# All 235 groups of a graph's count table built in the feature stage instead of 151 there and 84 in the edge pass

## What was changed

All 235 groups are built in the feature stage, seven or eight to a block (`BLOCK_W`), and none in the edge pass. They go through four PSUM banks instead of two and four f16 buffers instead of two. The zeros of `h_tab`, one store of 4160 KB at the stage's start before, are written in eight parts between the blocks' group stores. The first loads of `x` come after the groups of blocks 24 and 26. ScalarE now copies a quarter's groups before that quarter's features, not after them. TensorE begins the edge pass when all groups have been copied out.

```diff
-W1, W2 = NREAL - 2 * SUBS, 2
-BLOCK_W = [6 if b == 0 else 5 for b in range(NBLK)]
+BLOCK_W = [NREAL * (b + 1) // NBLK - NREAL * b // NBLK for b in range(NBLK)]
-BBS = (4, 5)
+BBS = (4, 5, 6, 7)
+KEPT_W = 4
...
-            pe.wait_ge(built.evicted, evicted)
+            wait_past(pe, built.evicted, w + 1 - len(BBS))
...
-            act.wait_ge(s_stored[par], seq * 16 + 16)
-            act.activation(counts[:, par, :], PS[:, bank, :], ACT.Copy).then_inc(built.evicted, 1)
+            wait_past(act, s_stored[w % KEPT_W], w // KEPT_W * 16)
+            act.activation(counts[:, w % KEPT_W, :], PS[:, BBS[w % len(BBS)], :], ACT.Copy).then_inc(built.evicted, 1)
...
@@ scalar, feature stage
                         q, slot = 4 * b + cc, cc % 2
+                        for _ in range(BLOCK_W[b] // 4 + (cc < BLOCK_W[b] % 4)):
+                            window_act(act, w)
+                            w += 1
                         act.wait_ge(s_fm, q + 1)
...
-                        for _ in range(BLOCK_W[b] // 4 + (cc < BLOCK_W[b] % 4)):
-                            window_act(act, w, w % 2, w // 2, BBS[w % 2])
-                            w += 1
@@ tensor, edge step
-                    for k in range(W2):
-                        w = window_no(i, j, k)
-                        window_pe(pe, w, window_pair(i, j, k)[0], BBS[0], w + 2)
...
                 pe.wait_ge(s_fe, 2 * 4 * NBLK)
+                pe.wait_ge(built.evicted, NREAL)
@@ vector, edge step
-                    w = window_no(i, j, 0)
-                    los = tile_starts(dve, w, W2)
-                    shift_codes(dve, w, los)
...
-                    window_dve(dve, w, window_pair(i, j, 0)[0], 0, los[0])
                     if not last:
                         scale(*nxt)
-                    window_dve(dve, window_no(i, j, 1), window_pair(i, j, 1)[0], 1, los[1])
@@ sync
-                sp.dma_start(h_tab.rearrange("(b p) f -> p b f", p=P), outs[:, 0:1, :].to_broadcast([P, NP // P, RW])
-                             ).then_inc(s_hz, 16)
...
+                for b in range(NBLK):
+                    for _ in range(BLOCK_W[b]):
+                        window_sp(sp, w)
+                        w += 1
+                    if b < NC * 3 and b % 3 == 1:
+                        at_row = b // 3 * CW
+                        sp.dma_start(h_tab[at_row:at_row + CW, :].rearrange("(b p) f -> p b f", p=P),
+                                     outs[:, 0:1, :].to_broadcast([P, 4, RW])).then_inc(s_hz, 16)
+                    if b in (24, 26):
+                        load_x((b - 24) // 2)
```

More of the change, by code:

```diff
@@ L64 @@
 NTW = NBLK * P // WK
-W1, W2 = NREAL - 2 * SUBS, 2
-BLOCK_W = [6 if b == 0 else 5 for b in range(NBLK)]
-NWIN = W1 + W2 * TURNS_SORTED * G
-ROWS = NWIN * WK
+BLOCK_W = [NREAL * (b + 1) // NBLK - NREAL * b // NBLK for b in range(NBLK)]
+ROWS = NTW * WK
 TILES, TILES_SORTED = -(-E // P), -(-(E + ADDED * N) // (4 * P)) * 4
@@ L159, in gnn_kernel @@
         work = sb("work", [P, WLEN])
-        side = sb("side", [P, 4096])
+        side = sb("side", [P, 4608])
         stg = sb("stg", [P, 9216])
@@ L187, in gnn_kernel @@
         thr = sb("thr", [1, SUBS])
-        win_f = sb("win_f", [P, NWIN])
+        win_f = sb("win_f", [P, NTW])
         rel = sb("rel", [P, 8, DEPTH])
-        lo_i = sb("lo_i", [1, NWIN], I32)
+        lo_i = sb("lo_i", [1, NTW], I32)
         past_i = sb("past_i", [1, NTW + 1], I32)
@@ L194, in gnn_kernel @@
         other = side[:, 512:2560].bitcast(F16).rearrange("p (s n) -> p s n", s=RING)
-        counts = side[:, 2560:3072].bitcast(F16).rearrange("p (s n) -> p s n", s=2)
+        counts = side[:, 2560:3584].bitcast(F16).rearrange("p (s n) -> p s n", s=KEPT_W)
         held = {}
@@ L215, in gnn_kernel @@
         s_rel = nc.alloc_semaphore("codes_shifted")
-        s_stored = [nc.alloc_semaphore(f"window_stored{i}") for i in range(2)]
+        s_stored = [nc.alloc_semaphore(f"window_stored{i}") for i in range(KEPT_W)]
         def shift_codes(dve, first, los):
@@ L224, in shift_codes, with window_dve @@
                                   ALU.subtract).then_inc(s_rel, 1)
-        def window_dve(dve, w, par, k, lo):
+        def window_dve(dve, w, k, lo):
             dve.wait_ge(s_rel, w + 1)
@@ L231, in window_dve @@
             for j in range(DEPTH):
-                s = par * DEPTH + j
+                s = (w * DEPTH + j) % RING
                 dve.tensor_scalar(code[:, s, :], iota_c[:, 0:P], rel[:, k, j:j + 1], None, ALU.is_equal)
@@ L235, in window_dve, with window_pe, window_act, window_sp @@
                                   ).then_inc(built.pair, 1)
-        def window_pe(pe, w, par, bank, evicted):
-            pe.wait_ge(built.evicted, evicted)
+        def window_pe(pe, w):
+            wait_past(pe, built.evicted, w + 1 - len(BBS))
             for j in range(DEPTH):
-                s = par * DEPTH + j
+                s = (w * DEPTH + j) % RING
                 pe.wait_ge(built.pair, w * DEPTH + (j + 2))
-                pe.matmul(PS[:, bank, :], code[:, s, :], other[:, s, :], start=(j == 0), stop=(j == DEPTH - 1)
+                pe.matmul(PS[:, BBS[w % len(BBS)], :], code[:, s, :], other[:, s, :], start=(j == 0), stop=(j == DEPTH - 1)
                           ).then_inc(built.free, 1)
-        def window_act(act, w, par, seq, bank):
+        def window_act(act, w):
             act.wait_ge(built.free, w * DEPTH + (DEPTH + RING))
-            act.wait_ge(s_stored[par], seq * 16 + 16)
-            act.activation(counts[:, par, :], PS[:, bank, :], ACT.Copy).then_inc(built.evicted, 1)
[L254 to L260, removed]
+            wait_past(act, s_stored[w % KEPT_W], w // KEPT_W * 16)
+            act.activation(counts[:, w % KEPT_W, :], PS[:, BBS[w % len(BBS)], :], ACT.Copy).then_inc(built.evicted, 1)
+        def window_sp(sp, w):
+            sp.wait_ge(built.evicted, w + 1)
+            sp.dma_start(a_tab[w * P:(w + 1) * P, :], counts[:, w % KEPT_W, :]).then_inc(s_stored[w % KEPT_W], 16)
         def when(eng, flag):
@@ L290, in gnn_kernel @@
         s_ld, s_xl, s_at = [nc.alloc_semaphore(a) for a in ("vectors_loaded", "all_x_loaded", "weights_in")]
-        lists_i = stg[:, 5000:5000 + CQ + NWIN].bitcast(I32)
+        lists_i = stg[:, 5000:5000 + CQ + NTW].bitcast(I32)
         prod = [stg[:, 4096 + 2048 * i:4096 + 2048 * (i + 1)] for i in range(2)]
@@ L335, in _ @@
                 pool.iota(lists_i[:, 0:CQ], pattern=[[1, CQ]], base=0, channel_multiplier=0).then_inc(s_io, 1)
-                pool.iota(lists_i[:, CQ:], pattern=[[P, NWIN]], base=0, channel_multiplier=0).then_inc(s_io, 1)
+                pool.iota(lists_i[:, CQ:], pattern=[[P, NTW]], base=0, channel_multiplier=0).then_inc(s_io, 1)
                 for a, v in zip((key, dstm, srcr, typr), (N - 1, -1, PADSRC, 0)):
@@ L957, in gnn_kernel @@
         x_first, mid, h0, hn_b = [stg[:, 3840 + 1024 * i:4864 + 1024 * i] for i in range(4)]
-        xb = [x_first, side[:, 3072:4096]]
+        xb = [x_first, side[:, 3584:4608]]
         hin = stg[:, 7936:7936 + 4 * RW].rearrange("p (b f) -> p b f", b=4)
@@ L1020, in after @@
             return i + (j + d) // G, (j + d) % G
[L1022 to L1028, removed]
         def inside(i, j):
@@ L1106, in _ @@
                 act.wait_ge(s_in, 7)
-                for slot in range(2):
-                    act.sem_inc(s_stored[slot], 16)
                 w = 0
@@ L1165, in step @@
                     keep(i, j)
-                    for k in range(W2):
[L1167 to L1171, removed]
+                    if not last:
+                        act.wait_ge(s_ex, num(*nxt, 1, 2))
+                        for half in range(2):
+                            scale(*nxt, 1, half)
                 def turned(c):
@@ L1220, in _ @@
                         for _ in range(BLOCK_W[b] // 4 + (cc < BLOCK_W[b] % 4)):
-                            window_pe(pe, w, w % 2, BBS[w % 2], w + 1)
+                            window_pe(pe, w)
                             w += 1
@@ L1360, in _ @@
                 dve.sem_inc(built.pair, 1)
-                dve.sem_inc(built.evicted, 2)
                 dve.sem_inc(s_gat, NQT)
@@ L1372, in _ @@
                     for k in range(many):
-                        window_dve(dve, w + k, (w + k) % 2, k, los[k])
+                        window_dve(dve, w + k, k, los[k])
                     w += many
@@ L1534, in _ @@
                 sp.wait_ge(s_in, 7)
-                sp.dma_start(h_tab.rearrange("(b p) f -> p b f", p=P), outs[:, 0:1, :].to_broadcast([P, NP // P, RW])
-                             ).then_inc(s_hz, 16)
-                sp.dma_start(a_tab[NREAL * P:NTW * P, :].rearrange("(w p) c -> p w c", p=P),
-                             outs[:, 0:1, 0:CQ // 2].bitcast(F16).to_broadcast([P, NTW - NREAL, CQ])).then_inc(s_hz, 16)
                 sp.dma_start(feat_tab[PADSRC * R:PADSRC * R + 1, :], pad_row[:, :]).then_inc(s_pr, 16)
@@ L1548, in load_x @@
```

(19 more changed lines are left out.)

## The computation

```python
h = relu(layernorm(x))
feat_all = einsum('ni,rhid->rnhd', h, conv_weights)        # every node under every relation
e = leaky_relu(el + er); ex = exp(e - segment_max(e)[dst])
x = x + segment_sum(ex / denom[dst] * feat_all[type, src], dst) + h_bias
h = relu(layernorm(x)) @ W_in + b_in
deg = maximum(segment_sum(1, dst), 1)
for l in range(3):
    agg = segment_sum(h[src], dst) / deg
    h = relu(agg @ W_agg[l] + h @ W_self[l] + b_hid[l])
out = x + h @ W_out + b_out
```

## The kernel as it stood

| what | value |
|---|---|
| time, median of 3 runs (lowest to highest) | 2646.12 us (2614.37 to 2650.12) |
| the profiled execution's own time, and its span | 2635.7 us, 2633.8 us |
| TensorE busy | 2096.3 us, 80% |
| VectorE busy | 1402.8 us, 53% |
| ScalarE busy | 709.7 us, 27% |
| GpSimd busy | 663.0 us, 25% |
| first and last gather start | 596.2 us, 1476.1 us |

### One profiled run, no edit

The page is one execution under the profiler, slowest core; times in us unless marked ns, Lnnn a source line. Parts: engine busy times, 40 slices in busy tenths (PEclk is TensorE's granted clock), DMA queues, the critical chain, the costliest instruction groups (busy, mean ns, idle before and its releaser), DMA issues. The chain is left out here.

```text
span 2633.8 us, 30015 instructions
## 1 busy us (share of the span) xinstructions
PE 2096.3 (80%) x9258; PEld 1136.4 (43%) x9259; DVE 1402.8 (53%) x3828; ACT 709.7 (27%) x2133; POOL 663.0 (25%) x549
## 2 busy tenths in 40 slices
PE   2358888782785777767867748999989999999999
PEld 1323333331453544444544423444454444544445
DVE  5746666662866877767767728888840101100001
ACT  0223333331643555535544521001000100100000
POOL 3200000005887766757775300000000000000000
PEclk9689999995977888878878979999989999999999
DMA  5043333334444454535554323232222332233332
GB/s 154 7 155 121 117 124 119 122 121 131 130 134 120 136 149 125 146 107 149 147 143 117 92 74 116 82 98 71 85 75 81 90 90 80 81 115 105 115 103 80
DMA packets 249426, 290.29 MB, mean 110 GB/s; under 512 B 53217, under 2 KB 212134, under 8 KB 248998
## 3 DMA queue, kind: packets, MB, share of 16 engines
q1 hardware_dynamic: 195166, 181.12, 22.7%
q0 software_dynamic: 24192, 67.12, 9.6%
q10 hardware_dynamic: 29896, 39.99, 4.3%
HBM read 201.20 MB, written 86.96 MB: 109 GB/s over the span
## 5 line engine op out<-in xcount | busy, mean ns | idle before, releaser
L1917 PE MATMUL PS<-a_sb,y_sb 128*128 128x512 f16 (+2 forms) x4320 | 876.7, 364 | 45.1 <-DVE y_sb L1993 32.3
L1077 POOL DMA_INDIRECT work<-feat_tab,fidx_i x504 | 622.1, 1234 | 756.4 <-issue 644.5
L1917 PEld LDWEIGHTS PS<-a_sb,y_sb 128*128 128x128 bf16 (+1 forms) x4320 | 409.4, 99 | 512.1 <-issue 72.9
L244 PE MATMUL PS<-side 128*128 128x512 f16 x940 | 267.0, 409 | 212.8 <-ACT side L252 188.0
L1139 ACT ACTIVATE work<-work 128x64 f32<-128x64 f32 x1344 | 332.6, 335 | 0.0
L234 DVE TENSOR_SCALAR side<-iota_c,col_t 128x512 f16<-128x512 f16 x940 | 324.7, 345 | 0.0
L233 DVE TENSOR_SCALAR side<-iota_c,rel 128x128 f16<-128x128 f16 x940 | 231.6, 246 | 135.6 <-PE PS L244 135.6
L1286 PE MATMUL PS<-work,stg 128*128 128x260 f32 x1008 | 292.5, 441 | 2.2 <-ACT work L1139 2.2
L244 PEld LDWEIGHTS PS<-side 128*128 128x128 f16 x940 | 87.7, 105 | 396.3 <-ACT side L252 265.4
L2007 DVE TENSOR_TENSOR mean<-PS,rdeg 128x1024 f32<-128x1024 f32 (+1 forms) x24 | 27.2, 1134 | 416.0 <-PE PS L1917 415.7
L1859 ACT ACTIVATE hT<-mean,bh_c 128x512 f32<-128x512 f32 (+1 forms) x48 | 30.3, 678 | 792.2 <-DVE mean L2011 792.2
(11 more groups left out here) (243 smaller groups left out, 1643.1 us busy)
## 6 DMA issues: line engine op xcount, KB each, us to landing
a_sb<-a_tab SPq DMA_DIRECT2D x126, 640.0 KB, 4.4
feat_tab<-stg ACTq DMA_DIRECT2D x120, 260.0 KB, 2.1
a_tab<-side SPq DMA_DIRECT2D x235, 128.0 KB
stg<-dst_tab SPq DMA_DIRECT2D x42, 384.0 KB
work<-feat_tab,fidx_i POOLq DMA_INDIRECT x504
h_tab<-outs SPq DMA_DIRECT2D x42, 130.0 KB
h_tab<-outs SPq DMA_DIRECT2D x1, 4160.0 KB, 16.0
stg<-h_tab SPq DMA_DIRECT2D x8, 520.0 KB
```

The source lines that it names most:

```text
L244: pe.matmul(PS[:, bank, :], code[:, s, :], other[:, s, :], start=(j == 0), stop=(j == DEPTH - 1)).then_inc(built.free, 1)
L1077: pool.indirect_dma_start(out=ring[:, s, 0:FE], out_offset=None, in_=feat_tab[:, :], in_offset=bass.IndirectOffsetOnAxis(ap=idx, axis=0)). ...
L1917: mm = pe.matmul(SUMS(ug, n)[:, f, :], y_sb[l % 2][0:rows_of, kb, s, f * P:(f + 1) * P], a_sb[0:rows_of, load % SLOTS, kb % KB, 0:n], star ...
```

## Forecast, written ahead of the run

TensorE's block rate was taken to bound the feature stage and GpSimd's gathers the edge pass. 2646 us + 35 (feature stage) - 140 (edge pass) gave about 2541; predicted 2540 us, range 2485 to 2600.

## Measured

The edit cost 6.4% of the run time.

The changed kernel takes 2803.43 us (median of 10 runs, 2788.46 to 2812.26); the kernel before, run beside it, 2643.01 us. The ratio is 1.0642, 95% interval 1.0592 to 1.0692: **6.4% slower**. The profiled execution spans 2810.5 us, 176.7 more than before.

The account below looks back on a forecast made before the run.

Parts of the forecast that it names:

- The feature stage was to grow by 35 us: Feature stage: building all groups there adds about 35 us (30 x 1.2), since four banks and buffers remove most VectorE idle.
- The block rate read from 180 to 560 us: Feature stage: 14.3 us a block before, forecast 15.0 to 15.5 us, with TensorE needing 15.6 at most.
- The gathers were to run free: Edge pass, GpSimd: without group builds beside it, a gather with its 0.30 us gap takes 1.25 us; 504 need 630 us.
- The gathers therefore set the pace there: Edge pass: GpSimd's 504 gathers, 622.1 us busy with only 106.2 us of waiting for sums, were taken as the limit.
- the edge pass was to lose 140 us: Edge pass: 165 us saved at best, 140 counted because stalls may move to other VectorE work.
- 35 us left of waiting for ring slots: Edge pass, GpSimd: ring waits of 35 us, included in the 725 us forecast where it is 880 before.
- the small wait before: Edge pass, GpSimd: only 106.2 us of waiting for the sums, read as the gathers setting the pace.
- VectorE's one-hots for a cost to the gathers: Edge pass: the gather beside VectorE's group builds takes 4.25 us instead of 0.94; moving the builds was to free it.
- The layers were to stay: Layers after the edge pass: no change in time.
- the end to come 10 us sooner: End of the edge pass: shorter last steps give 10 us, counted within the 165 us saved at best.
- The way to a slower kernel: Gathers slowed by other work, 20 us back; feature stage 17 us a block (+80): 2706 us; slower by over 2%: 0.03.

## Review

### Why the prediction was wrong

**The main cause.** 2541 us was predicted, 35 us more for the feature stage and 140 us less for the edge pass. But while GpSimd streams the 12 gathers of a step, TensorE's report that a product is done (the update of its semaphore) comes late, in most steps only 1.0 to 2.6 us behind the last gather. In the changed kernel VectorE waits 405.6 us in 40 of 42 steps for the report of the small er products, which pick each edge's destination term for its score, against 76.3 us in 10 steps before, and every later part of the step hangs on that report. From the first gather to the last the edge pass takes 1035.1 us where it took 879.9. Three runs show that the gathers do it. With each burst made to wait for the report, and nothing else changed, the wait is 131.8 us and the kernel takes 2603.35 us, against 2803.43 with the change and 2648.7 before. With VectorE's one-hots put back as work that nobody reads, the gathers are held up again, the wait is 55.3 us and the kernel takes 2627.55 us. With TensorE's products put back alone the wait is 390.1 us and the kernel takes 2793.99 us.

**The feature stage was to grow by 35 us.** Right in kind, too high: the first gather starts 9.7 us later (605.86 against 596.21 us). The block rate read from 180 to 560 us came out as predicted, 15.0 us for 14.3. But it isn't the whole stage's: from the first feature product to the last the kernel before took 439.5 us, 14.7 a block, and the changed one 448.5.

**The gathers were to run free.** Right: the longest gather falls from 4.25 to 1.91 us, the mean from 1234 to 1001 ns, their sum by 117.6 us.

**"The gathers therefore set the pace there", so the edge pass was to lose 140 us, with 35 us left of waiting for ring slots.** This step failed: GpSimd waits 393.4 us for the sums that free the slots, 106.2 before, so the time freed became a wait. The step took the small wait before as a sign that the rest of the edge step would keep up with faster gathers by itself. That rest is a chain of its own: er products, scores, sums, and back to the ring slots that the gathers fill. Before, the report of the er products mostly came while one gather was held up, so the chain and the gathers ran side by side. The faster burst of 15.5 us goes on without a pause when the er products end, and the report comes after it; then the burst, 2.0 us to the report and 6.3 us to the next burst stand in a row, 23.8 us in the step from 1210 to 1234 us. The profile before had the sign, ten waits at the reader of the er products with 76.3 us in all, the longest 28.5 us at the start, where 36 gathers run in a row. The prediction took VectorE's one-hots for a cost to the gathers and didn't ask what came through in the pause.

**The layers were to stay, and the end to come 10 us sooner.** The layers' matrix products stayed (874.5 us busy, 876.7 before). From the last gather to the end it takes 1169.6 us where it took 1157.7: the chain now trails the gathers, and the last er products are read 17.8 us after the last gather's start, where it was 2.4 us before it. With the feature stage and the edge pass that is 9.7 + 155.1 + 11.9 = 176.7 us, the whole difference of the spans.

**The way to a slower kernel** was priced at 2706 us, from gathers slowed by other work and a feature stage of 17 us a block. Neither came; the kernel is slower although the gathers are faster.

**How sure the mechanism is.** That gathers running beside the er products are the cause is shown by changing when the gathers start, and nothing else. In the steady steps it isn't their bytes: with 16 bytes a row in place of 1040, in one run, the wait is 379.3 us. What inside the chip delays the report isn't shown. The delay isn't a fixed time: in the changed kernel VectorE waited 32.1 us at the start, behind 36 gathers in a row, 5.5 to 10.7 us in the 39 other late steps, and the report came at once in the last step, when no gather runs. Behind the same 36 gathers the wait was 13.5 us with TensorE's products put back, and with 16 bytes a row the report of the er products came at once there; why isn't shown. Nor does it need the burst's end every time: in the kernel before, a held report came at 1000.6 us while gathers went on. And early in a burst reports come at once: 5.7 us into one, a transpose released ScalarE within 0.1 us.

The trace also keeps the times of a part of the semaphore updates. For the er products drawn as done at 1225.45 us the update stands at 1233.73, and VectorE moves at 1233.82: the update itself is late, not its way to VectorE. Of TensorE's updates kept from the changed kernel's edge pass, 233 of the 234 for products drawn as done between bursts or in a burst's first 6 us stand within 0.5 us of the drawn end; of the 46 for products drawn as done later in a burst, one stands 0.9 us after it and the others 3.9 to 26.8 us. In that later part VectorE's 24 updates stand within 0.05 us of its ends, and 15 of ScalarE's 57 come 0.5 to 3.5 us late.

The Trainium skill, "Perfetto Trace Analysis", section "Tensor Engine Instruction (MATMUL, LD_WEIGHTS)", says that TensorE's end in a trace is computed, and that the semaphore goes out when PSUM has acknowledged the writes. The trace agrees that the two can part, by 8.3 us in the step at 1225.45, so the drawn end alone doesn't say whether the products or only their report is late. With TensorE's products put back, these are drawn from 1215.48 us on and the er products before them are read only at 1224.87, which speaks for the report, but drawn times don't prove it. The Trainium skill, "SBUF — State Buffer", section "Who interferes with whom", holds that VectorE, in some of its modes, and GpSimd exclude each other on a shared port pair and that TensorE and ScalarE never wait on anyone. The first agrees with the gather of 3.39 us beside the one-hots put back. The second is a rule on the ports of SBUF, and no run here shows TensorE waiting for a port; it leaves the late report unexplained.

### What to carry to other kernels

Before work is taken from an engine that holds another one up, look at which waits end during the hold-up: a faster stream can cover the moment in which a third engine's result used to come through. When indirect gathers run in long bursts beside a latency chain through TensorE, look at the waits that the profile puts down to "remote" behind TensorE's small products. Letting each burst start on the chain's report took the whole loss back here: 2603.35 us, 1.7% under the kernel before (ratio 0.9755 to 0.9913), though not the 4% that was predicted for the freed gathers.

### What the runs showed of the hardware that was not expected

- TensorE's reports can be late while GpSimd streams gathers of 0.95 us with gaps of 0.30 us: er products drawn as done at 1225.45 us, 9.1 us into a burst, were read at 1233.82. Of the 46 updates that the changed kernel's trace keeps for products drawn as done over 6 us into a burst, 45 are 3.9 to 26.8 us late; with 16 bytes a row the first report of the er products behind such a start wasn't late. It isn't only these products: with bursts waiting for the report, a 48x48 transpose drawn as done at 1068.12 us released ScalarE at 1072.04.
- VectorE's reports went through in the same burst: an instruction that ended at 1067.80 us let TensorE start at 1067.86. ScalarE's were late at times, by up to 3.5 us.
- A wait put into GpSimd's queue made this kernel 7% faster, and so did 16 useless instructions a step on VectorE (6%); 8 useless products a step on TensorE changed the time by 0.3%, with the granted clock of the edge pass up from 0.67 to 0.75.
